# Masking with the row maximum, modulation as matrix columns, a feature-block first normalisation and one list schedule

### What does this kernel compute?

```python
mod = (silu(c) @ wmod).reshape(1, 6, 1, -1)
sa, ca, ga, sb, cb, gb = (mod[:, i] for i in range(6))
ga, gb = (sign(g) * max(|g|, 0.25) for g in (ga, gb))
h = layernorm(x) * (1 + ca) + sa
q, k, v = (h @ ((qw - 8) * repeat(scales, 128)) for each)
q, k = rope(q), rope(k)
scores = where(causal, q @ k.T / sqrt(128), lowest)
ctx = softmax(scores) @ v
x = x + ga * (ctx @ ((qw_o - 8) * scales_o))
h = layernorm(x) * (1 + cb) + sb
x = x + gb * (h @ W_base.T + b_base + two of eight low-rank experts)
```

### What was edited?

Four things are done. First, the causal mask was added by a matmul of an identity with a mask tile inside each score product; now VectorE adds a 1024-column mask row block in one instruction that also takes the (negated) maximum and writes the masked, negated scores to SBUF, where ScalarE takes the exponential in place. The PSUM slot is free after the maximum, and was free after the exponential.

```diff
             def scores(n, t, h):
...
                         pe.matmul(dst, qh, k_lo[:, c:e], start=False, stop=False)
-                        if e == width:
-                            pe.matmul(ps[:, width - P:width], ident16[:, :], mask16[:, :], start=False, stop=False)
                         mm = pe.matmul(dst, ql, k_hi[:, c:e], start=False, stop=True)
...
             def maxima(n, t, h):
...
-                dve.tensor_reduce(neg_max[:, u:u + heads(t)], src, AX.X, ALU.max, negate=True).then_inc(max_done, 1)
+                for i, ps in enumerate(scores_at(t, h)):
+                    ins = dve.tensor_tensor_reduce(out=probs(t, h + i), in0=ps, in1=mask16[:, S - width:S], scale=-1.0,
+                                                   scalar=3e38, op0=ALU.add, op1=ALU.min,
+                                                   accum_out=neg_max[:, u + i:u + i + 1])
+                ins.then_inc(max_done, 1)
...
             def exponentials(lap, t, h):
...
-                    ins = act.activation(probs(t, h + i), ps, ACT.Exp, bias=neg_max[:, u:u + 1],
-                                         scale=1.0, accum_out=row_sum[:, u:u + 1])
+                    ins = act.activation(probs(t, h + i), probs(t, h + i), ACT.Exp, bias=neg_max[:, u:u + 1],
+                                         scale=-1.0, accum_out=row_sum[:, u:u + 1])
...
             def free_slot(n, kind, a, b):
...
-                    pe.wait_ge(exp_done, unit(m, c, d))
+                    pe.wait_ge(max_done, unit(m, c, d))
```

```diff
-            def modulation(i):
...
-                    dve.scalar_tensor_tensor(row_tmp[u % 2], weights, 1.0, silu_row, ALU.mult, ALU.mult,
-                                             accum_out=mod_col[:, i, kt:kt + 1]).then_inc(mod_tmp, 1)
...
+            def columns_of(b, c):
...
+                for v in range(2):
+                    for kt in range(KT):
+                        mm = pe.matmul(mod_at(b, c)[v], mod_w[c][:, v, kt, :], silu[:, kt:kt + 1], start=kt == 0, stop=kt == KT - 1)
+                mm.then_inc(mod_ps, 1)
+
+            def gate_rows(i):
...
+                for c in range(KT):
+                    mm = pe.matmul(pt_ps[i][:, c * P:(c + 1) * P], mod_col[:, 4 + i, c:c + 1].to_broadcast([P, P]), ident[:, :],
+                                   start=True, stop=True)
```

```diff
-            x_pair(0)
-            mod_piece(0)
-            mod_piece(1)
-            for i in range(1, ST // 2):
+            for i in range(ST // 2):
                 x_pair(i)
...
+            first_codes(0)
+            for c in range(KT):
+                mod_piece(0, c)
+            first_codes(1)
...
+            def x_affine(kt):
...
+                act.activation(x_full[0][kt], x_bank[0][kt], ACT.Identity, bias=mod_col[:, 0, kt:kt + 1],
+                               scale=mod_col[:, 1, kt:kt + 1]).then_inc(x_affine_done, 1)
...
             def accumulate(lap, t):
-                if step(lap, t) == 1:
-                    dve.wait_ge(acc_zeroed, 1)
                 dve.wait_ge(out_filled, step(lap, t))
+                if lap == 0:
+                    dve.tensor_scalar(acc[:, t, :], out_ps[:, :], 0.0, None, ALU.add).then_inc(acc_done, 1)
+                    return
```

```diff
-        opening, lap_order = single_orders(opening_tasks(), 40.0), lap_orders()
-        closing = single_orders(closing_tasks(), 36.0, CLOSING_FAVOUR)
...
+        orders, _ = program_orders()
```

More of the change, by code:

```diff
@@ L92, in group_tasks @@
     for kt in range(KT):
-        work.add("pool", 1.0, "codes", kt, 0, [("low_o", kt + 2, 0, 1) if kt < 2 else ("codes", kt - 2, 0, 0)]
+        work.add("pool", 0.85, "codes", kt, 0, [("low_o", kt + 2, 0, 1) if kt < 2 else ("codes", kt - 2, 0, 0)]
                  + [("project", PROJ - 1, kt, 1)])
@@ L151 @@
             "high_ffn": "high_o", "low_ffn": "low_o"}
[L152 to L159, removed]
+LOAD = 5.0
+DEPTH = 2
 def layernorm_tasks(work, n, tiles, ready, arrival):
@@ L176, in layernorm_tasks @@
-        work.add(("dve", "pool")[n], (0.62, 1.3)[n], "h_low", t, n, [("h_high", t, n, 0)])
-MOD, CONSTANTS = 52.0, 20.0
-def opening_tasks():
-    work = Tasks()
-    for task, (engine, cost, names, release) in group_tasks().items():
-        if early(task):
-            work[task] = (engine, cost, [x for x in names if not x[3] and x[0] != "low_o"], release)
-    for kt in range(KT):
[L189 to L198, removed]
-    for i in range(2):
[L200 to L205, removed]
-    return work
@@ L209, in closing_tasks @@
[L209 to L222, removed]
-    for t in ORDER:
[L224 to L229, removed]
@@ new lines, in second_layernorm_tasks @@
+def second_layernorm_tasks(work):
+    layernorm_tasks(work, 1, ORDER, lambda t: [("mix_add", t, 0, 0)], lambda i: 0.0)
+    for i, t in enumerate(ORDER):
+        bank = ("affine", ORDER[i - DEPTH], 1, 0) if i >= DEPTH else ("max", *UNITS[-1], 0)
+        work.add("pe", 0.43, "turn_h", t, 1, [("normed", t, 1, 0), bank])
+        work.add("act", 1.45, "affine", t, 1, [("turn_h", t, 1, 0)] + [("h_low", ORDER[i - DEPTH], 1, 0)] * (i >= DEPTH))
+        work.add("act", 0.55, "h_high", t, 1, [("affine", t, 1, 0)])
+        work.add("pool", 1.3, "h_low", t, 1, [("h_high", t, 1, 0)])
+    work["affine", ORDER[0], 1][2].append(("scale_o", REP - 1, 0, 0))
@@ new lines, with first_layernorm_tasks @@
+X_ARRIVAL, MOD_ARRIVAL = (5.5, 7.7, 9.9, 12.1), 15.4
+CODES_ARRIVAL, ROPE_ARRIVAL, CONSTANTS = (13.2, 23.1, 28.6, 29.7, 30.8, 32.0), 27.5, 32.5
+def first_layernorm_tasks(work):
+    layernorm_tasks(work, 0, range(ST), lambda t: [], lambda i: X_ARRIVAL[i // 2])
+    for t in range(ST):
+        work.add("pe", 0.43, "turn_x", t, 0, [("normed", t, 0, 0)])
+    work.add("pe", 0.43, "turn_rest", 0, 0, [("turn_x", ST - 1, 0, 0), ("column_out", 0, KT - 2, 0)])
+    for kt in range(KT):
+        turned = [("turn_rest", 0, 0, 0)] if kt == KT - 1 else [("turn_x", ST - 1, 0, 0)]
+        work.add("act", 0.5, "x_affine", kt, 0, [("column_out", 0, kt, 0), ("turn_x", ST // 2 - 1, 0, 0)])
+        work.add("act", 0.53, "x_high", kt, 0, [("x_affine", kt, 0, 0)])
+        work.add("act", 0.5, "x_high", kt, 1, [("column_out", 0, kt, 0)] + turned)
+        work.add("dve", 0.62, "x_full", kt, 0, [("x_high", kt, 1, 0)])
+        work.add("dve", 0.7, "x_low_a", kt, 0, [("x_high", kt, 0, 0)])
+        work.add("pool", 1.3, "x_low_b", kt, 0, [("x_high", kt, 1, 0), ("x_full", kt, 0, 0)])
@@ new lines, with program_tasks, own, more @@
+LAST = NKV - 1
+def program_tasks():
+    work = Tasks()
+    def own(task, g):
+        return (g, *task)
+    for g in range(NKV):
+        for task, (engine, cost, names, release) in group_tasks().items():
+            work[own(task, g)] = (engine, cost, [own(x[:3], g - x[3]) for x in names if g >= x[3]], release)
+    def more(g, table):
+        for task, (engine, cost, names, release) in table.items():
+            work[own(task, g)] = (engine, cost, [own(x[:3], g) for x in names], release)
+    def also(g, task, *names):
+        work[own(task, g)][2].extend(own(x, g) for x in names)
+    table = Tasks()
+    first_layernorm_tasks(table)
+    table.add("act", 0.3, "silu_exp", 0, 0, (), 2.5)
+    table.add("dve", 0.5, "silu", 0, 0, [("silu_exp", 0, 0, 0)])
+    table.add("act", 0.3, "constants", 0, 0, (), CONSTANTS)
+    for b in range(3):
+        for c in range(KT):
+            if b:
+                before = [("columns", b - 1, c, 0), ("x_low_b", KT - 1, 0, 0)] + [("column_out", 1, 0, 0)] * (b == 2)
+            else:
+                before = [("x_affine", KT - 2, 0, 0)] if c == KT - 1 else [("column_out", 0, c - 1, 0)] if c else [("silu", 0, 0, 0)]
+            arrival = MOD_ARRIVAL + 2.2 * c if b == 0 else 35.5 + 2.2 * c if b == 1 else 0
+            table.add("pe", 1.8, "columns", b, c, before, arrival)
+            if b == 0 or c == KT - 1:
+                table.add("dve", 0.08, "column_out", b, c * (b == 0), [("columns", b, c, 0)])
+    table.add("dve", 0.4, "gate_sign", 0, 0, [("column_out", 2, 0, 0)])
+    for j in range(PROJ):
+        for part in range(2):
+            table.add("pool", 0.45, "codes_first", j, part, (), CODES_ARRIVAL[j])
+    more(0, table)
+    for kt in range(KT):
+        del work[0, "codes", kt, 0]
+        for j in range(PROJ):
+            names = work[0, "project", j, kt][2]
+            names.remove((0, "codes", kt, 0))
+            names.extend([(0, "codes_first", j, kt // 2, 0), (0, "x_low_a", kt, 0), (0, "x_low_b", kt, 0)])
+    for j in range(PROJ):
+        for kt in range(KT):
+            names = work[0, "project", j, kt][2]
+            names[:] = [x[:4] for x in names]
+    also(0, ("first_part", 2, 0), ("codes_first", PROJ - 1, 1))
+    engine, cost, names, _ = work[0, "rotate", 0, 0]
+    work[0, "rotate", 0, 0] = (engine, cost, names, ROPE_ARRIVAL)
+    also(0, ("max", ORDER[0], 0), ("constants", 0, 0), ("turn_rest", 0, 0))
+    also(0, ("output", ORDER[0], 0), ("column_out", 2, 0))
+    table = Tasks()
+    for kt in range(KT):
```

(212 more changed lines are left out.)

394 lines of the change are left out of this document (205 added, 189 removed).

### Where does the old version spend its time?

The page is one execution under the profiler, slowest core; times in us unless marked ns, Lnnn a source line. Parts: engine busy times, 40 slices in busy tenths (PEclk is TensorE's granted clock), DMA queues, the critical chain, the costliest instruction groups (busy, mean ns, idle before and its releaser), DMA issues.

```text
span 1097.2 us, 15239 instructions
## 1 busy us (share of the span) xinstructions
PE 1027.6 (94%) x5292; PEld 817.2 (74%) x5292; DVE 838.0 (76%) x1252; ACT 657.7 (60%) x1300; POOL 659.7 (60%) x636
## 2 busy tenths in 40 slices
PE   2667999999999999999999999999999999999887
PEld 1434888788778887788778877888778877787665
DVE  7797769877896779686987789677968698677545
ACT  3625756756675757575666667575757576565610
POOL 2487456935594539655693559453965479456850
PEclk9978999999999999999999999999999999999989
DMA  5501110021001100021002100110011101311002
GB/s 196 220 1 39 54 44 1 1 77 59 0 1 59 50 28 1 25 69 44 1 1 78 59 1 1 58 60 18 1 30 63 44 1 39 92 35 49 21 1 77
DMA packets 21436, 46.59 MB, mean 42 GB/s; under 512 B 3560, under 2 KB 3824, under 8 KB 20848
## 3 DMA queue, kind: packets, MB, share of 16 engines
q1 hardware_dynamic: 21360, 45.63, 12.7%
HBM read 43.52 MB, written 2.10 MB: 42 GB/s over the span
## 4 chain that ended last, share of the span: by engine, by line
PE 83%; DVE 11%; issue 3%; ACT 2%; POOL 1%; DMA 0%; DVEq 0%; SPq 0%; ACTq 0%; POOLq 0%
PE bank L1269 14%; PE bank L1229 12%; PE bank L1230 12%; PE bank L1231 12%; PE bank L1310 11%; PE bank L1301 7%; PE bank L1297 6%; PE bank L1298 6%; PE bank L1300 2%; DVE proj_f L1058 2%; DVE prob L1020 1%; DVE prob L1071 1%; DVE w_f L1058 1%; DVE prob L1000 1%; DVE ctx_lo L1107 1%
## 5 line engine op out<-in xcount | busy, mean ns | idle before, releaser
L783 POOL TENSOR_SCALAR prob<-prob,inv_sum 128x1024 f32<-128x1024 f32 (+7 forms) x256 | 195.0, 771 | 232.4 <-DVE inv_sum L1082 230.5
L827 ACT ACTIVATE pt_hi<-bank 128x512 fp32r<-128x512 f32 x288 | 171.5, 598 | 155.4 <-PE bank L1310 103.4
L1102 DVE TENSOR_TENSOR pt_lo<-bank,pt_hi 128x512 fp32r<-128x512 f32 x288 | 196.9, 684 | 54.3 <-ACT pt_hi L827 53.3
L900 ACT ACTIVATE prob<-bank,neg_max 128x1024 f32<-128x1024 f32 (+7 forms) x256 | 188.3, 740 | 81.5 <-DVE neg_max L1097 80.7
L1097 DVE TENSOR_REDUCE neg_max<-bank 128x1 f32<-128x1024 f32 (+5 forms) x192 | 183.4, 955 | 62.1 <-PE bank L1301 60.5
L1310 PE MATMUL bank<-ident,prob 128*128 128x128 f32 x1152 | 172.6, 273 | 1.8 <-DVE pt_lo L1102 1.8
L1310 PEld LDWEIGHTS bank<-ident,prob 128*128 128x128 f32 x1152 | 141.6, 141 | 31.0 <-DVE pt_lo L1102 3.4
L1269 PE MATMUL bank<-h_hi,w_hi 128*128 128x512 f32 x384 | 135.1, 434 | 21.8 <-DVE proj_f L1058 11.7
L1301 PE MATMUL bank<-k_hi,q_lo 128*128 128x512 f32 (+5 forms) x384 | 152.2, 396 | 0.0
L1297 PE MATMUL bank<-k_hi,q_hi 128*128 128x512 f32 (+5 forms) x384 | 138.9, 362 | 4.0 <-ACT prob L900 3.8
L752 POOL TENSOR_TENSOR proj_f<-proj_f,cos_s 128x512 f32<-128x512 f32 x64 | 91.7, 1433 | 75.7 <-ACT rot_b L827 75.7
(11 more groups left out here) (140 smaller groups left out, 1902.3 us busy)
## 6 DMA issues: line engine op xcount, KB each, us to landing
w_int<-in_qkv_w SPq DMA_DIRECT2D x32, 384.0 KB, 3.0
w_int<-in_o_w SPq DMA_DIRECT2D x32, 256.0 KB, 2.6
w_f<-in_o_s SPq DMA_DIRECT2D x32, 256.0 KB, 3.6
prob<-in_hid SPq DMA_DIRECT2D x4, 512.0 KB, 10.6
acc<-in_mod_t SPq DMA_DIRECT2D x2, 1024.0 KB, 8.4
acc<-in_wmod SPq DMA_DIRECT2D x1, 2048.0 KB, 10.4
prob<-in_mod_t SPq DMA_DIRECT2D x2, 1024.0 KB, 7.8
out_x<-acc SPq DMA_DIRECT2D x8, 256.0 KB, 2.1
```

The source lines that it names most:

```text
L783: ins = pool.tensor_scalar(probs(t, g), probs(t, g), inv_sum[:, u:u + 1], 1.0, ALU.mult, ALU.mult)
L900: ins = act.activation(probs(t, h + i), ps, ACT.Exp, bias=neg_max[:, u:u + 1], scale=1.0, accum_out=row_sum[:, u:u + 1])
L1102: dve.tensor_tensor(pt_lo[:, u, :], pt_ps[u][:, :], f32(pt_hi[:, u, :]), ALU.subtract).then_inc(pt_lo_done, 1)
```

### How long did it take before?

| | us |
|---|---|
| median of three runs | 1098.43 (1098.39 to 1098.88) |
| the profiled execution, its own time | 1099.04 |
| its span in the profile | 1097.2 |
| PE (matmuls) busy | 1027.6 (94%) |
| DVE (VectorE) busy | 838.0 (76%) |
| ACT (ScalarE) busy | 657.7 (60%) |
| POOL (GpSimd) busy | 659.7 (60%) |
| PE busy in the first 137 us | 89.6 |
| PE busy from 137 to 274 us, a steady stretch | 136.1 |
| DVE busy from 548 to 685 us, its fullest steady stretch | 111.1 |
| PE busy in the last 57 us | 47.2 |
| row maxima on DVE, 192 instructions, busy | 183.4 |
| exponentials on ACT, 256 instructions, busy | 188.3 |

### Did it help?

Run time went down by 4.5%.

The kernel after took 1049.01 us (median of four, 1047.0 to 1050.4) beside 1098.66 us (1098.4 to 1099.0) before: a ratio of 0.9546 with a 95% interval of 0.9528 to 0.9565, 49.7 us less. Its profiled execution took 1047.94 us, with a span of 1046.1 us.

What follows compares the result with a forecast made beforehand. TensorE was taken to bound the kernel after the first 137 us, with the opening losing time to waits. 1098.4 less 17 (opening), 25 (groups) and 1 (closing) gave about 1055 us, range 1040 to 1073.

Steps and rivals of the forecast that it cites:

- 25 us for the groups: Eight groups: masking matmul about 20 us, plus part of L1301's 13 us excess, go from TensorE; counted as 25 us.
- 17 for the opening: Before 137 us: about 17 of 47.4 us TensorE idle time should go; first row maximum some 20 us earlier.
- 1 for the closing: Closing: one schedule across groups, perhaps 1 us less.
- two shares of the chain: Steady 548 us: masking matmul 1.8%, 9.9 us for four groups; L1301 8.0% beside L1298's 6.8%, 6.6 us.
- little of it lost again to the 96 tiny column products: Opening: modulation columns move to TensorE, mostly into its idle gaps, costing little of the about 17 us gained.
- Slots come free after the maximum, not after the exponential, which helps a queue that is already full only slightly: Groups: the earlier release of score slots was expected to help only slightly; no separate size given.
- 215 us of fused maxima and 845 us in all: VectorE: maxima from 183 to perhaps 215 us, about 845 us busy of some 1055, still below TensorE.
- The way to a slower kernel: Fused maximum costs twice the old, 183 us more; VectorE binds every group, about 1112 us; slower overall 0.04.

### Why was the prediction right, and which step was off?

The forecast was 1055 us, 1040 to 1073, faster with a chance of 0.94; the time was 1049.0. It summed 25 us for the groups, 17 for the opening and 1 for the closing. A ladder of four kernels splits the 49.7 us that were gained:

- **The main cause: the masking matmuls left TensorE.** With the fused masking alone, in the old order and with score slots held until the exponential as before, the kernel took 1074.05 us, 24.6 less than before; with the mask matmul put back into the changed kernel it took 1076.42, 27.4 more than without. The term of 25 us was right in mechanism and in size. With the fused masking alone a group's period fell from 118.6 to 115.6 us. I took the size from two shares of the chain, the mask's own and the excess of the score matmul behind it. I read their 548 us as four groups, but at 118.6 us a period they are 4.6, so eight groups give 17 and 11 us, not 20 and 13; the 25 us lie below the sum either way. The trace of the kernel with the mask put back shows both shares, in one wide product 0.04 us to the next start and 0.09 us longer behind it.
- **The opening, the columns, the joint order and its weights: 10.9 us more.** With all of the change but the early release, the schedule being told of the longer hold, the kernel took 1063.17 us. A group's period stayed as it was (115.6 and 115.5 us); in the profiled executions 8.8 us were gained by the end of group 0. The forecast had 18 for opening and closing together. The step that was mis-sized is "of the 47.4 us idle before 137 us about 17 should go, little of it lost again to the 96 tiny column products": 26.5 us of idle time went (20.9 us stay), but the column products fill about 25 us of it (four pieces of 11.9 us together up to 33 us, then eight of 1.7 us), and the first maximum came 11 us earlier, not 20. Three of these pieces, of 3.2 to 3.6 us at half pace, stand on the chain before the first projection; a run without them was not made. From 62 us VectorE's combining leads again. The granted clock was no better than before: 0.88, 0.89 and 0.68 from 40 to 100 us in steps of 20, where the kernel before had 0.91, 0.75 and 0.83. The later columns were not it: with the eight later pieces cut to a quarter the kernel took 1046.63 us, 2.4 less, within the uncertainty.
- **The early release of the score slots, with an order and weights made for it: the last 14.2 us.** Here the forecast failed: "Slots come free after the maximum, not after the exponential, which helps a queue that is already full only slightly". It helps nothing at all in the old order (1074.65 us with, 1074.05 without). But the new order is made around it: with the same order and the slots held, the kernel took 1091.43 us, and TensorE waited 24 us for slots; with the slots held and the order remade, 1063.17. With the release the period falls from 115.5 to 113.35 us. The queue looked full because in the trace of before TensorE waits only 3.8 us for slots, that is for the exponential (`PE bank L1297 <- ACT prob L900: 3.8, 3, 2.6`). That order had been scheduled with the late release, so that there would be few. A trace shows the waits an order left over, not what the order gave up to avoid them.
- **VectorE did not come to bind.** I expected 215 us of fused maxima and 845 us in all; they took 209 us (187.8, and 21.3 of accumulator reads), and VectorE was busy 822.5 of 1046.1 us. The way to a slower kernel, a maximum at twice the price, did not come up: at 128x1024 the fused form takes 1.22 us, as the plain maximum did. The 1112 us given for that case follow from none of the rows.
- **One schedule, and its weights.** I gave the joint schedule 1 us at the closing. With all its weights set to zero the kernel took 1061.27 us, 12.3 more. How the gain divides between the early release and the weights can't be told, since one was chosen for the other and no run has the slots held and the weights at zero.

The too large opening (18 against 10.9) and the missed release (14.2) partly cancelled, so the sum was 6 us off where its parts were 7 and 14.

The Trainium skill, on the page "TensorE: Matmul & The Clock Gate", section "Wait — 56ns, not 53.3ns?", gives start-to-start times at full clock of 55.6 ns for a back-to-back matmul of 128 columns and 215.7 ns for one of 512. An estimate from this section of the Trainium skill for 256 masks of 128 columns would be 14 us. The traces here do not agree: the 256 masks cost 24.6 and 27.4 us, and the 512-column score matmuls start 0.23 us apart at a granted clock of 1.00. A mask here stands between two matmuls of another kind and costs more behind it (0.09 us) than in itself (0.04 us); the measurement decides.

### What carries over to other kernels?

On an engine that is busy for 99% of a steady stretch, price an instruction by the starts of its neighbours with and without it, not by its own length: a small matmul of another kind in a row of like ones cost 0.10 us, of which 0.04 us were its own. When a change frees a buffer earlier, ask what order of work that allows and schedule anew before judging it: alone it was worth nothing here, and with an order and weights made for it 14 us. And an order so made leans on the release: undoing the release alone cost 42 us, with the order remade 14, so for what a release is worth, remake the order as well.

### What was not expected of the hardware?

- A bf16 matmul of 128 columns between two float matmuls let the next start after 0.04 us, but that next one, of 512 columns, held TensorE 0.32 us where its neighbour held it 0.23; one of 128 columns held it 0.14 where its neighbour held it 0.11. Without the mask the same matmuls held it 0.23 and 0.11.
- On VectorE, adding a mask, writing all 1024 columns and taking the maximum took 1.22 us, as long as the maximum alone (1.22 us), with a read of the accumulator of 83 ns behind it.
- Sixteen records of one-column products took 3.2 us at 16 to 25 us and 1.68 us from 44 us on, 0.21 and 0.11 us each. The granted clock of the first 31 us reads 1.00, but projections at 28 to 30 us start 0.43 us apart, which is their pace at a granted 0.50 (0.23 at 1.00). So TensorE was at the lower of its two levels (1.2 GHz) until 31.3 us, where the trace's own records of the granted clock begin, and a 1.00 read for the start of a kernel is to be checked against the pace of its matmuls.
